# Pairwise products split between two engines: GpSimd takes the two rectangles of four by four fields, VectorE the whole of eight by eight

**Profiler page.** How to read it: one execution, slowest core, us unless ns; L and a number is a source line. 1 busy time by engine, 2 the same in 40 slices (tenths; PEclk the granted TensorE clock), 3 DMA queues, 4 the chain that set the end, 5 groups by cost and what they waited for, 6 DMA issues and landing times.

```text
span 165.1 us, 6355 instructions
## 1 busy us (share of the span) xinstructions
PE 140.6 (85%) x2684; PEld 96.2 (58%) x2684; DVE 146.7 (89%) x144; ACT 122.6 (74%) x427; POOL 127.5 (77%) x88
## 2 busy tenths in 40 slices
PE   1965999999696969698989959889998989999783
PEld 1855468686373636465657646657656657548662
DVE  2359999999999999999999999799999898978931
ACT  3033163687979797989799877979998998997830
POOL 0777766898988888897979898988888899895200
PEclk9999699999999999999999999999999999999999
DMA  2343472231303040313131231313040310000000
GB/s 55 83 127 111 132 239 85 65 100 34 99 29 104 10 119 14 98 39 99 32 93 44 53 82 36 99 36 101 14 119 6 107 28 4 4 2 8 2 0 0
DMA packets 7847, 10.37 MB, mean 63 GB/s; under 512 B 4615, under 2 KB 5512, under 8 KB 7819
## 3 DMA queue, kind: packets, MB, share of 16 engines
q0 software_dynamic: 3072, 8.39, 17.8%
q1 hardware_dynamic: 4602, 1.58, 4.0%
q10 hardware_dynamic: 144, 0.00, 0.0%
HBM read 9.89 MB, written 0.08 MB: 60 GB/s over the span
## 4 chain that ended last, share of the span: by engine, by line
POOL 49%; PE 22%; issue 13%; DMA 11%; ACT 3%; DVE 1%; DVEq 0%; POOLq 0%
POOL X L360 26%; POOL PR L342 23%; DMA X<-in_table,idx 9%; PE Y L749 7%; PE T L721 2%; PE YD L734 1%; PE T L795 1%; DMA vocab_sb<-in_vocab 1%; ACT prod L446 1%; PE T L899 1%; PE ZB L809 1%; PE Y L809 1%; PE Y L755 1%; ACT prod L455 1%; PE ZB L771 1%
## 5 line engine op out<-in xcount | busy, mean ns | idle before, releaser
L342 DVE TENSOR_TENSOR PR<-T,XT 128x1024 f32<-128x1024 f32 (+5 forms) x70 | 102.0, 1502 | 4.5 <-ACT XT L407 4.5
L360 POOL DMA_INDIRECT X<-in_table,idx x64 | 61.8, 966 | 21.0 <-issue 16.3
L749 PE MATMUL Y<-PR,w_sb 128*32 128x272 f32 x1024 | 67.4, 401 | 7.0 <-DVE PR L342 6.9
L342 POOL TENSOR_TENSOR PR<-XT 128x2048 f32<-128x2048 f32 (+1 forms) x15 | 57.8, 3857 | 2.3 <-ACT XT L407 2.1
L446 ACT ACTIVATE prod<-prod,bias_sb 128x256 f32<-128x256 f32 x114 | 56.2, 500 | 0.7 <-DVE prod L619 0.7
L749 PEld LDWEIGHTS Y<-PR,w_sb 128*32 128x32 f32 x1024 | 31.5, 111 | 29.0 <-DVE PR L342 8.1
L619 DVE TENSOR_TENSOR prod<-U,ZB 128x2048 f32<-128x2048 f32 (+2 forms) x18 | 33.9, 1891 | 0.5 <-PE ZB L771 0.5
L407 ACT ACTIVATE XT<-T 128x1024 f32<-128x1024 f32 (+1 forms) x18 | 16.7, 930 | 19.7 <-PE T L721 11.4
L434 ACT ACTIVATE Y<-Y,bias 128x136 f32<-128x136 f32 x64 | 21.6, 338 | 10.1 <-PE Y L755 10.0
L721 PE MATMUL T<-ident_sb,X 128*128 128x128 f32 x128 | 21.6, 301 | 8.1 <-DMA X<-in_table,idx 8.0
L721 PEld LDWEIGHTS T<-ident_sb,X 128*128 128x128 f32 x128 | 17.7, 209 | 10.6 <-DMA X<-in_table,idx 10.5
(11 more groups left out here) (79 smaller groups left out, 92.8 us busy)
## 6 DMA issues: line engine op xcount, KB each, us to landing
X<-in_table,idx POOLq DMA_INDIRECT x64, 2.8
w_sb<-in_w SPq DMA_DIRECT2D x1, 512.0 KB
w_sb<-in_w SPq DMA_DIRECT2D x1, 226.0 KB
H<-sums_rows SPq DMA_DIRECT2D x9, 8.0 KB, 2.0
sel_sb<-in_sel SPq DMA_DIRECT2D x1, 128.0 KB
w3row_sb<-in_w3row SPq DMA_DIRECT2D x1, 128.0 KB
sums_rows<-zz SPq DMA_DIRECT2D x7, 8.0 KB, 2.4
ident_sb<-in_ident SPq DMA_DIRECT2D x1, 64.0 KB, 2.1
```

The source lines that it names most:

```text
L342: return eng.tensor_tensor(pr, x0.broadcast_to(shape), x1.broadcast_to(shape), ALU.mult)
L360: pool.indirect_dma_start(out=X[:, n % NV, g, :], out_offset=None, in_=table, in_offset=bass.IndirectOffsetOnAxis(ap=idx[:, NT * n + g:NT ...
L749: pe.matmul(Y[TR * j:TR * j + TR, h, 0:YC], w0_sb[:, c, :], PR[:, n % NPB, h, c, CB * j:CB * (j + 1), :].rearrange("q b s -> q (b s)"), st ...
```

**Starting point.**

| | before |
|---|---|
| time, median of 3 runs | 166.98 us (166.46 to 167.13) |
| the profiled execution: its own time, its span | 166.9 us, 165.1 us |
| VectorE (DVE) busy | 146.7 us, 89% of the span |
| TensorE (PE) busy | 140.6 us, 85% |
| GpSimd (POOL) busy | 127.5 us, 77% |
| ScalarE (ACT) busy | 122.6 us, 74% |
| products on VectorE (L342) | x70, 102.0 us busy |
| products on GpSimd (L342) | x15, 57.8 us busy |
| gathers on GpSimd (L360) | x64, 61.8 us busy |
| chain of waits that ended last | POOL 49%, PE 22%, issue 13%, DMA 11%, ACT 3%, DVE 1% |

**Reference program.**

```python
def _L0_rec_ref(x, Ws, bs):
    B_, F_, E_ = x.shape                      # 512, 16, 256
    xk = x
    outs = []
    for i in range(n_layers):                 # 3
        z = jnp.einsum('bfe,bge->bfge', x, xk).reshape(B_, F_ * F_, E_)
        z = jnp.swapaxes(z, 1, 2)
        z = jnp.einsum('bcl,oc->bol', z, Ws[i]) + bs[i][None, :, None]
        z = jax.nn.relu(z)
        z = jnp.sum(z, axis=-1)
        outs.append(z)
        xk = jnp.broadcast_to(z[:, :, None], (B_, F_, E_))
    return jnp.concatenate(outs, axis=1)
...
    h = jnp.concatenate([z.reshape(z.shape[0], -1), dense_ctx], axis=1)
    h = jnp.maximum(h @ W_top1 + b_top1, 0.0)
    h = jnp.maximum(h @ W_top2 + b_top2, 0.0)
    y = h @ W_top3
```

**Modification.** GpSimd no longer multiplies rows of the eight by eight in stages 2 to 14 but the two rectangles of four by four (in stages 9 and 14 row 0 of the eight by eight as well, as an operation of its own). VectorE multiplies the whole eight by eight in one operation (rows 1 to 7 in stages 9 and 14) and no four by four. `spread_z(n-2)` stands behind that operation, then the two by two, `outer(n-2)` and the one by one. The last stage is as before.

```diff
--- before.py
+++ after.py
@@ -44,8 +44,9 @@
 ROOT_HALF = float(np.sqrt(np.float32(0.5)))
 
 
+
 POOL_FIRST = 2
-POOL_ROWS = {9: 5, 14: 5, NU - 1: 8}
+POOL_ROWS = {9: 1, 14: 1, NU - 1: 8}
 
 
 STAGES = [(s, l) for s in range(NU + 1) for l in range(2) if 0 <= s - l < NU]
@@ -72,8 +73,18 @@
 FLOW = 2
 FIRST = 7
 
-def pool_rows(n):
-    return POOL_ROWS.get(n, 4) if n >= POOL_FIRST else 0
+def pool_rects(n):
+
+    if n < POOL_FIRST:
+        return []
+    return ([(8, 0, POOL_ROWS[n])] if n in POOL_ROWS else []) + ([(4, 0, 4)] if n < NU - 1 else [])
+
+
+def dve_rects(n):
+
+    first = POOL_ROWS.get(n, 0)
+    return ([(8, first, 8)] if first < 8 else []) + ([(4, 0, 4)] if (4, 0, 4) not in pool_rects(n) else []) + \
+        [(2, 0, 2), (1, 0, 1)]
 
 
 def act_share(half):
@@ -373,7 +384,9 @@
                 for qs in ([[0], [1]] if n == NU - 1 else [[0, 1]]):
                     pool.wait_ge(xt_ready, NQ * n + qs[-1] + 1)
                     pr, _, x = views(n, qs)
-                    multiply(nc.gpsimd, pr, x, x, (8, 0, pool_rows(n))).then_inc(pool_products, 1)
+                    for rect in pool_rects(n):
+                        last = multiply(nc.gpsimd, pr, x, x, rect)
+                    last.then_inc(pool_products, 1)
                 if n < NU - 2:
                     gather(n + 2)
             pool.wait_ge(bias_in, 16)
@@ -646,11 +659,11 @@
 
             for n in range(NU):
                 wait(dve, y_ready, 2 * (n - NPB + 1))
-                left = [(8, pool_rows(n), 8)] if pool_rows(n) < 8 else []
+                rects = dve_rects(n)
                 if n == 0:
                     for q in range(NQ):
                         dve.wait_ge(xt_ready, q + 1)
-                        for rect in [(4, 0, 4)] + left + [(2, 0, 2), (1, 0, 1)]:
+                        for rect in rects:
                             last = products(n, [q], rect)
                         last.then_inc(dve_products, 1)
                 elif n < NU - 1:
@@ -658,28 +671,27 @@
                         dve.wait_ge(mask_ready, 1)
                         spread_z(0)
                     dve.wait_ge(xt_ready, halves_filled(n))
-                    for rect in left:
+                    for rect in rects[:-2]:
                         products(n, [0, 1], rect)
                     if n > 2:
                         spread_z(n - 2)
-                    products(n, [0, 1], (4, 0, 4))
+                    products(n, [0, 1], rects[-2])
                     if n >= 2:
                         outer(n - 2, [0] if n == 2 else [0, 1])
-                    products(n, [0, 1], (2, 0, 2))
-                    products(n, [0, 1], (1, 0, 1)).then_inc(dve_products, 1)
+                    products(n, [0, 1], rects[-1]).then_inc(dve_products, 1)
                 else:
                     dve.wait_ge(xt_ready, halves_filled(n))
-                    for rect in left + [(4, 0, 4), (2, 0, 2)]:
+                    for rect in rects[:-1]:
                         products(n, [0], rect)
                     spread_z(n - 2)
-                    products(n, [0], (1, 0, 1)).then_inc(dve_products, 1)
-                    for rect in left + [(4, 0, 4)]:
+                    products(n, [0], rects[-1]).then_inc(dve_products, 1)
+                    for rect in rects[:-2]:
                         products(n, [1], rect)
                     outer(n - 2, [0])
                     outer(n - 2, [1])
-                    products(n, [1], (2, 0, 2))
+                    products(n, [1], rects[-2])
                     spread_z(n - 1, 0)
-                    products(n, [1], (1, 0, 1)).then_inc(dve_products, 1)
+                    products(n, [1], rects[-1]).then_inc(dve_products, 1)
 
             outer(NU - 2, [0], 0)
             spread_z(NU - 2, 1)
```

**After the run.** The edit cost 1.1% of the run time.

The changed kernel took 168.16 us (median of 10 runs, 167.65 to 169.96) against 166.79 us for the kernel before (10 runs, 166.35 to 167.49): a ratio of 1.0106, 95% interval 1.0068 to 1.0144. It is slower by about 1% (the ratio is that of the two means; that of the two medians is 1.008).

The account below looks back on a forecast made before the run. GpSimd was taken to bound the kernel where the change acts. The sum was 166.98 + 0 (VectorE's merge) + 0.1 (second GpSimd start) + 0.2 (later spread) = 167.3 us, range 165.3 to 169.7.

Parts of the forecast that it names:

- the case in which GpSimd's operation gets dearer: GpSimd, each stage: short rows cost 0.1 to 0.2 us more, 1.2 to 2.4 in all, giving 168.5 to 169.7 us.
- GpSimd's pace bounds the kernel where the change acts, and its last gather releases the tail: GpSimd runs without real pause, multiplications 8.67 us apart; its last gather, issued at 130.23, lets TensorE's last transposes start.
- The new rectangles cost GpSimd the same 3.73 us: GpSimd's multiplication: still 2048 elements, in rows of four instead of eight; at 3.73 us the gathers keep their pace.
- A second start on GpSimd costs 0.1 us: Two special stages: one GpSimd operation of 4.71 us split in two; second start 0.1 us, one before the last gather.
- VectorE's merged operation is worth 0 at the end: VectorE, each stage: one operation fewer saves at most 0.15 us, counted 0 as VectorE does not release the last gather.
- The later spread costs 0.1 to 0.2 us, in the last full stage: Spread some 2.1 us later; its TensorE matmul moves from 131.40 to about 132.4, before data at 133.12; 0.2 summed.

Follow-up runs that it names:

- the late spread alone: Kernel before, with VectorE's spread put behind the four by four and the outer product behind the two by two: 167.41 us against 166.83, ratio 1.0059.
- the GpSimd half alone: Changed kernel, VectorE's eight by eight cut in two again in stages 2 to 14, spread between, GpSimd on the four by four: 168.52 us, ratio 1.0110.

**Why the prediction was right, and where it was not.**

It forecast 167.3 us as the likeliest, 0.3 us more than before, and 165.3 to 169.7 as the range, with chances of 22% for faster, 40% for the same and 38% for slower. The kernel took 168.16 us, 1.4 us more than the 166.79 of the kernel before. The bound that it named was right; the sum was not, and the range held the result because it had room for the case in which GpSimd's operation gets dearer; that the number fell inside says little for the sum.

*GpSimd's pace bounds the kernel where the change acts, and its last gather releases the tail.* Right, and the main cause of the outcome. GpSimd's multiplication of 2048 elements rose from 3.73 to 3.85 us; over eleven such stages and one special stage (4.71 to 4.96 us) that is 1.57 us, the last gather was issued 1.59 us later, and the profiled execution was 1.51 us longer. With VectorE's work and order put back in stages 2 to 14 and only GpSimd on the four by four rectangles, the kernel still took 168.52 us against 166.83, ratio 1.011 (1.008 to 1.0141). The 8.67 us between two multiplications, without a pause between them, had told it: what is added per stage on that engine is paid twelve times before the last gather.

*The new rectangles cost GpSimd the same 3.73 us.* This is the step that failed, a term sized at 0 that measured 0.12 us per stage, 1.44 us over the twelve. No row of before had GpSimd on such a pattern. The text did name 0.1 to 0.2 us more as a possibility, with 168.5 to 169.7 us behind it, but put 0 into its sum without a row that showed it. The reason it gave, rows of four instead of eight, was wrong: with GpSimd on four columns of eight rows of the eight by eight, again rows of four, the operation took 3.72 us and the kernel 166.73 us. Nor was it VectorE's longer operation beside it: with that cut in two again GpSimd's still took 3.85 us. With two operations of 1024 elements side by side on GpSimd, the surcharge of the four by four was the same 0.12 us as at 2048, and its cause is open.

The Trainium skill, "GPSIMD Engine Reference", section 3.1, gives 4497 ns for a tensor_tensor add of 2048 fp32 elements and counts about 2.6 cycles per element. Here 2048 products, each operand repeated along one dimension, took 3.73 us or 3.85 us by the pattern alone, so the measurement decides.

*A second start on GpSimd costs 0.1 us.* Nearly right: row and rectangle together took 4.96 us, 1.11 more than the rectangle alone (3.85), where 0.98 + 0.1 was counted.

*VectorE's merged operation is worth 0 at the end.* Right for the time: it took 4414 ns instead of two of 2279, and VectorE waited 2.79 us in front of its last-stage spread, where it had waited 0.66. No run has the merged operation without the late spread, so its worth alone was not measured.

*The later spread costs 0.1 to 0.2 us, in the last full stage.* (The spread is VectorE's small operation that feeds TensorE; it now stands behind the whole eight by eight.) This term was too small, and looked for in the wrong stage. The prediction looked only at the last full stage, where it moved the spread's matmul from 131.40 to about 132.4; no row gives that 1.0 us, and a spread 2.1 us later, as it said itself, would have come behind the gather's data at 133.12. With the late spread alone this matmul stood at 131.63, 0.23 us later. After the whole change it stood at 132.98, still ahead of the data at 134.63, and at 133.02 with VectorE's order put back, so that move came with GpSimd's pace. What was left out are the early stages: there TensorE waited up to 2.07 us for the spread, its granted clock was lower after such waits (0.57 from 74.0 to 77.5 us, 1.00 in the kernel before), and 32 matmuls took 3.45 us instead of 2.04. With the late spread alone the kernel took 167.41 us against 166.83, ratio 1.0059 (1.0021 to 1.0096), with the last gather no later than before (130.13 us for 130.23). So alone it costs about 0.6 us in the median; that the lower clock is what costs it is likely, but was not isolated.

The two costs don't seem to add: the GpSimd half alone measured 1.011, the late spread alone 1.006, together 1.0106. Their sum would be 1.017, above the 1.0144 to which the interval of the changed kernel reaches, but it is itself uncertain by about 0.005, so this is not settled. Both can delay the same transposes, and the reading that only the later of the two counts fits, but was argued and not isolated. With GpSimd relieved of its extra rows the last gather was issued 1.34 us earlier, and the time was 167.65 us, 0.5 us less by the medians and 1.05 by the ratios; in its profiled run, a slower one, the last transposes stood behind the late spread instead.

**What to carry to other kernels.**

On an engine that runs its stages back to back, an operation with the same number of elements is not the same operation: a new access pattern needs a measured price, here 3% of one operation times twelve stages, before work is swapped for it. And moving a small operation back on one engine moves everything that stands behind its consumer in another engine's queue: count the wait in every stage, not only in the last one, and look at TensorE's granted clock behind it.

**What the runs showed of the hardware that was not expected.**

GpSimd charged 0.12 us more for the four by four rectangles than for the same number of products in the eight by eight, at 1024 elements (2132 against 2013 ns) and at 2048 (3847 against 3726), and nothing for rows of four as such (3723). VectorE's 27 operations of 2048 elements, rectangles of both sizes, took 2279 ns in the mean before, and 2279 ns again with rows of four in the eight by eight.

A TensorE wait of 1.6 us in front of the spread, in an engine busy 85% of the span, was followed by a stretch near the lower clock in the early stages (0.57 as a mean of 3.5 us), but similar waits did not always lead to one: with the late spread alone, the stretch of 60 to 75 us had waits of 0.53 and 1.70 us and a clock of 1.00:

```profile
60.00:75.00 15.00, 12.77 (x304) 9.09 (x296) 15.00 (x11) 13.52 (x54) 13.43 (x9) 1.00 0.21 57
```

The kernel before had waits of nearly the same length in its early stages, in front of the contraction and not of the spread, and its clock stayed at 1.00 from 20 us on:

```profile
42.84 2.04 PE L749 MATMUL Y<-PR,w_sb 128*32 128x272 f32 x32 [1.49 <-DVE PR L342]
```

What makes one wait cost the clock and another not is not shown.
